# A two-layer vision tower with routed experts: loads split at 64 rows, low halves moved behind sums, weights converted in twelve pieces

### What does this kernel compute?

```
h = patches @ W + b, class token in front, + positions
h = h + attention0(layernorm(h))      # 16 heads, causal, relative bias
h = h + shared_ffn(layernorm(h)) + sum over the 2 chosen of 7 experts: weight * expert(layernorm(h))
h = h + attention1(layernorm(h))      # 16 heads, causal
n = layernorm(h)
h = h + (silu(n @ (w_gate/127).T) * (n @ (w_up/127).T)) @ (w_down/127).T   # int32 weights, hidden 768
```

### Which lines change?

Each group's load becomes two, of partitions 0 to 63 and 64 to 73. The lower half of layer 1's qkv weights is made ahead of the first two sums, that of the out weights behind the first three products with the head mask, in both layers. ScalarE converts the FFN's weights in twelve pieces, four in each of turns 0, 5 (`late`) and 6 (`near`), and GpSimd makes their lower halves in the last turn, ahead of its last `lower_out`.

```diff
             def load_routed(g, b):
-                sp.dma_start(yg[b], rows).then_inc(s_gat[b], 16)
+                sp.dma_start(yg[b][0:R64], rows[0:R64]).then_inc(s_gat[b], 16)
+                sp.dma_start(yg[b][R64:W2], rows[R64:W2]).then_inc(s_gat[b], 16)
...
             def attention(l):
-                pool.wait_ge(s_upper, 2 * l + 2)
+                pool.wait_ge(s_upper, 2 * l + 1)
                 pool.tensor_tensor(qkv_p[1], (qkv_w, qkv_w1)[l], qkv_p[0].bitcast(F32), ALU.subtract).then_inc(s_lower, 1)
-                pool.tensor_tensor(out_p[1], (out_w, out_w1)[l], out_p[0].bitcast(F32), ALU.subtract).then_inc(s_lower, 1)
+                if l == 1:
+                    sum_routed(0, 0, 0)
+                    sum_routed(1, 1, 0)
...
                 km(a, 0, 2)
+                pool.wait_ge(s_upper, 2 * l + 2)
+                pool.tensor_tensor(out_p[1], (out_w, out_w1)[l], out_p[0].bitcast(F32), ALU.subtract).then_inc(s_lower, 1)
                 if l == 1:
                     sum_routed(2, 0, 1)
...
                         lower_out(a, g - 1, 1 - b)
                     if X.last:
+                        if l == 1:
+                            lower_ffn()
                         return
...
+                def lower_ffn():
+                    pool.wait_ge(C.h, 2 * GROUPS)
+                    pool.wait_ge(s_upper, 8)
+                    pool.tensor_tensor(gu1_lo, gu1_w, gu1_hi.bitcast(F32), ALU.subtract).then_inc(s_lower, 1)
+                    pool.wait_ge(s_upper, 10)
+                    pool.tensor_tensor(dn1_lo, dn1_w, dn1_hi.bitcast(F32), ALU.subtract).then_inc(s_lower, 1)
...
                 lower_out(a, GROUPS - 1, 1)
-                if l == 1:
-
-                    pool.wait_ge(C.h, 2 * GROUPS)
-                    for k, (w, (upper, lower)) in enumerate(((gu1_w, gu1_p), (dn1_w, dn1_p))):
-                        pool.wait_ge(s_upper, 5 + k)
-                        pool.tensor_tensor(lower, w, upper.bitcast(F32), ALU.subtract).then_inc(s_lower, 1)
...
             stores()
-            sum_routed(0, 0, 0)
-            sum_routed(1, 1, 0)
             attention(1)
...
+                def ffn_weights(k):
+                    piece = slice(k % 2 * I1, (k % 2 + 1) * I1)
+                    rows = slice(k % 2 * 3, (k % 2 + 1) * 3)
+                    c = k // 2 % 2
+                    if k == 0:
+                        act.wait_ge(s_w1, 32)
+                    if k < 4:
+                        act.activation(gu1_w[:, c, piece], gu1_i[:, c, piece], ACT.Copy, scale=SCALE1).then_inc(s_deq, 1)
+                    elif k < 8:
+                        act.wait_ge(s_deq, k - 3)
+                        act.activation(gu1_hi[:, c, piece], gu1_w[:, c, piece], ACT.Copy).then_inc(s_upper, 1)
+                    elif k < 10:
+                        act.activation(dn1_w[:, rows], dn1_i[:, rows], ACT.Copy, scale=SCALE1).then_inc(s_deq, 1)
+                    else:
+                        act.wait_ge(s_deq, k - 5)
+                        act.activation(dn1_hi[:, rows], dn1_w[:, rows], ACT.Copy).then_inc(s_upper, 1)
...
                     probs_t(n, 0)
-                    if X.first and l == 1:
-                        dequantise_gate_up()
+                    if l == 1 and X.weights is not None:
+                        ffn_weights(X.weights)
                     exps(n + 1, 1)
...
                 def out_proj(g, m, bk):
+                    pe.wait_ge(s_lower, 2 * l + 2)
                     pe.wait_ge(a.OTs, FREE + g + 1)
...
-                pe.wait_ge(s_lower, 2 * l + 2)
+                pe.wait_ge(s_lower, 2 * l + 1)
                 project(0, 0, 0, 2)
```

More of the change, by code:

```diff
@@ L267, in over_body @@
         def over_body(eng, l, step):
-            first, body, near, last = ORDERS[l]
+            first, body, late, near, last = ORDERS[l]
             step(0, 0, first)
@@ L274, in over_body @@
                     step(2 * i + k, k % 2, body)
-            step(GROUPS - 3, 1, body)
+            step(GROUPS - 3, 1, late)
             step(GROUPS - 2, 0, near)
@@ L434, in attention @@
                         step(2 * i + k, k % 2, body, i + 2 if l == 1 else None)
-                step(GROUPS - 3, 1, body, None)
+                step(GROUPS - 3, 1, late, None)
                 step(GROUPS - 2, 0, near, None)
@@ L487, in sum_routed @@
             def sum_routed(g, b, turn):
-                pool.wait_ge(s_gat[b], 16 * turn + 16)
+                pool.wait_ge(s_gat[b], 32 * turn + 32)
                 pool.tensor_tensor(yg[b][:, :, 0], yg[b][:, :, 0], yg[b][:, :, 1], ALU.add).then_inc(C.sum, 1)
@@ L673, in step @@
                     probs_t(n + 1, 1)
-                    if X.first and l == 1:
-                        upper_gate_up()
+                    if l == 1 and X.weights is not None:
+                        ffn_weights(X.weights + 1)
                     if not X.last:
@@ L684, in step @@
                     probs_t(n + 2, 2)
-                    if X.first and l == 1:
-                        dequantise_down()
+                    if l == 1 and X.weights is not None:
+                        ffn_weights(X.weights + 2)
                     exps(n + 3, 3)
@@ L693, in step @@
                     probs_t(n + 3, 3)
-                    if X.first and l == 1:
-                        upper_down()
+                    if l == 1 and X.weights is not None:
+                        ffn_weights(X.weights + 3)
                     if not X.last:
@@ L1641, with __init__ @@
 class Turn:
-    def __init__(self, absent, earlier=None, tail=(), comb=False, near=False):
+    def __init__(self, absent, earlier=None, tail=(), comb=False, near=False, weights=None):
         self.order = TENANTS + list(tail)
@@ L1648, in __init__ @@
         self.first, self.last = earlier is None, bool(tail)
-        self.comb, self.near = comb, near
+        self.comb, self.near, self.weights = comb, near, weights
     @staticmethod
@@ L1686, in orders @@
     merged = () if comb else ("comb0", "comb1")
-    first = Turn(merged + ("out0p", "out1p"), comb=comb)
+    first = Turn(merged + ("out0p", "out1p"), comb=comb, weights=0)
     body = Turn(merged, first, comb=comb)
     body.earlier = body
-    near = Turn(("comb0", "comb1"), body, near=True)
+    late = Turn(merged, body, comb=comb, weights=4)
+    near = Turn(("comb0", "comb1"), late, near=True, weights=8)
     last = Turn(("comb0", "comb1", "proj0", "proj1", "mean", "proj2", "proj3", "var", "proj4", "proj5"), near,
                 tail=("out0", "out1"))
-    return first, body, near, last
+    return first, body, late, near, last
 ORDERS = [orders(False), orders(True)]
```

### Where does the old version spend its time?

One profiled execution on the slowest core, in us unless ns is written; L12 is line 12 of the kernel. 1 busy time (PEld: TensorE's weight loads), 2 busy tenths in 40 slices (PEclk: granted clock), 3 DMA queues, 4 the chain that ended last, 5 costly groups with the idle time before them and its releaser, 6 DMA issues.

```text
span 1228.1 us, 28332 instructions
## 1 busy us (share of the span) xinstructions
PE 1070.6 (87%) x10404; PEld 904.6 (74%) x10405; DVE 628.7 (51%) x1174; ACT 616.5 (50%) x1035; POOL 391.6 (32%) x271
## 2 busy tenths in 40 slices
PE   5989799888979986999999999980579898969998
PEld 5877677766667665888888888870467777769998
DVE  3236577733323324666666666640156767724443
ACT  3446466644434432555555555540275556535554
POOL 2145345335333433122211122220444545341110
PEclk9989899989889987999999999995678999889999
DMA  6550000062111113010111110104100000000000
GB/s 224 193 219 3 4 2 3 3 281 52 21 20 20 20 20 94 31 34 32 32 34 34 34 33 31 34 26 107 51 25 30 32 1 2 3 1 21 20 10 31
DMA packets 30818, 57.45 MB, mean 47 GB/s; under 512 B 12892, under 2 KB 22314, under 8 KB 29588
## 3 DMA queue, kind: packets, MB, share of 16 engines
q1 hardware_dynamic: 16184, 44.06, 10.4%
q0 software_dynamic: 13328, 10.66, 3.2%
q10 hardware_dynamic: 1228, 1.60, 0.4%
HBM read 41.51 MB, written 14.67 MB: 46 GB/s over the span
## 4 chain that ended last, share of the span: by engine, by line
PE 56%; issue 11%; DVE 10%; POOL 10%; ACT 9%; DMA 3%; SPq 0%; DVEq 0%; ACTq 0%; POOLq 0%
PE ps L1189 19%; PE ps L1194 11%; PE ps L1196 9%; PE ps L1195 9%; POOL routed_in L454 7%; DVE Sb L846 5%; PE ps L1567 2%; DVE mx L841 2%; ACT RTs L618 2%; ACT vts L598 1%; DMA x_in<-in_xT_dram 1%; ACT RTs L616 1%; DMA yg<-routed_out 1%; POOL xn L388 1%; PE ps L1300 1%
## 5 line engine op out<-in xcount | busy, mean ns | idle before, releaser
L478 POOL DMA_INDIRECT routed_out<-yt,tile_to x43 | 65.4, 1521 | 289.5 <-DVE yt L1124 289.5
L1102 DVE TENSOR_TENSOR tile_w<-arena,tile_w 128x1408 fp32r<-128x1408 f32 x86 | 139.3, 1621 | 35.7 <-ACT tile_w L776 35.7
L1189 PE MATMUL ps<-arena,shared 128*128 x516 | 130.9, 395 | 1.0 <-ACT shared L772 1.0
L1194 PE MATMUL ps<-tile_w,xTs 128*128 128x352 f32 x344 | 120.1, 349 | 2.4 <-DVE xTs L1107 2.4
L776 ACT ACTIVATE tile_w<-arena 128x1408 fp32r x86 | 118.2, 1375 | 6.6 <-issue 6.6
L941 DVE TENSOR_TENSOR Hd<-Sg,ps 128x296 f32<-128x296 f32 x96 | 44.4, 462 | 146.4 <-ACT Sg L717 140.3
L765 ACT ACTIVATE shared<-ps 128x352 f32<-128x352 f32 x86 | 39.9, 463 | 145.8 <-PE ps L1196 141.4
L1196 PE MATMUL ps<-tile_w,xTs 128*128 128x352 f32 x344 | 112.0, 326 | 0.0
L1195 PE MATMUL ps<-tile_w,xTs 128*128 128x352 f32 x344 | 111.9, 325 | 0.0
L1189 PEld LDWEIGHTS ps<-arena,shared 128*128 128x128 f32 x516 | 90.8, 189 | 28.0 <-issue 15.6
L1189 PE MATMUL ps<-xn,shared 128*128 128x296 f32 x352 | 109.2, 457 | 0.0
(11 more groups left out here) (195 smaller groups left out, 2648.0 us busy)
## 6 DMA issues: line engine op xcount, KB each, us to landing
arena<-in_ew_dram SPq DMA_DIRECT2D x7, 2176.0 KB
x_in<-in_xT_dram SPq DMA_DIRECT2D x7, 888.0 KB, 4.9
xt<-routed_in SPq DMA_DIRECT2D x43, 129.0 KB, 2.0
yg<-routed_out SPq DMA_DIRECT2D x8, 592.0 KB
out_dram<-h SPq DMA_DIRECT2D x8, 296.0 KB, 2.7
routed_in<-zero_x SPq DMA_DIRECT2D x13, 129.0 KB, 10.5
gu_i<-in_gu_dram SPq DMA_DIRECT2D x1, 1536.0 KB, 21.5
shared<-in_gu_dram SPq DMA_DIRECT2D x1, 1408.0 KB, 7.5
```

The source lines that it names most:

```text
L478: pool.indirect_dma_start(ys, bass.IndirectOffsetOnAxis(tile_to[b][:, 0:1], 0), yt[b][:], None).then_inc(s_yt, 16)
L1102: dve.tensor_tensor(tile_w[half][1], gate_up_of(w, half), tile_w[half][0].bitcast(F32), ALU.subtract).then_inc(s.wl, 1)
L1189: return pe.matmul(out_, lhsT, rhs, start=start, stop=stop)
L1194: pe.matmul(out_, w[1], x[0], start=start, stop=False)
```

### What were the times without the change?

| | before |
|---|---|
| median of 3 runs (lowest to highest) | 1228.11 us (1226.44 to 1228.93) |
| the profiled execution: its time, its span | 1229.97 us, 1228.1 us |
| busy over the span: TensorE, VectorE, ScalarE, GpSimd | 87%, 51%, 50%, 32% |
| 829 to 879 us (results read back, layer 1 begins): TensorE busy, granted clock | 9.65 us of 50, 0.50 |
| 1067 to 1084 us (end of the last attention): the same | 9.74 us of 17, 0.87 |
| 1084 to 1100 us (start of the last FFN): the same | 11.20 us of 16, 0.79 |
| weights on ScalarE in turn 0: gate/up scaled, rounded; down scaled, rounded | 2.75, 2.75; 1.47, 1.47 us |
| lower halves for layer 1 on GpSimd: qkv, out | 3.43, 1.26 us |

### What happened to the run time?

Change in run time: -2.4%.

The changed kernel takes 1199.22 us (median of 4 runs, 1197.35 to 1202.07), the kernel before 1228.52 us beside it (1226.44 to 1231.0). The ratio is 0.9763 with a 95% interval of 0.9735 to 0.9791, so 26 to 33 us less.

A forecast was written before the change was run, and what follows sets the result against it. Two stretches of idle TensorE were taken to bound the kernel: reading back the experts' results (22 us to gain) and the end of attention (6 us). With the other terms cancelling, 28 us gave 1200 us, range 1193 to 1209.

The forecast's parts named there:

- The loads: Reading back the experts' results: split loads reach most DMA engines, second sum starts near 840.5 us, not 862.9, gaining 22 us.
- The rows' layout in memory: Rival at the group loads: row layout, not partition count, makes them slow; part of the 1231 us case, slower given 0.02.
- The lower half of the qkv weights: Before the first two sums: its 3.4 us of work fits ahead of them, under the load.
- The end of attention: Last turn: GpSimd's 10.1 us of conversions nearly fit its 12 us idle, giving back 6 us of TensorE's 7.2 us wait.
- The turns: Turns of attention: ScalarE's gain in turn 0, the out weights' delay and the eight pieces' cost cancel within a microsecond.
- turn 0's relief on ScalarE: Turn 0: ScalarE loses 5.5 us of 8.4 us of work, worth some 1.5 us.
- the later lower half of the out weights: Behind the first three products with the head mask: it delays the third sum by 1.3 us.
- the eight pieces in turns 5 and 6: Turns 5 and 6: pieces of about 0.7 us fall mostly into ScalarE's waits, costing 0.7 us.

### Why the prediction came out near, and where it was wrong

**The loads.** Held. The prediction took a load of 74 partitions to reach about two of sixteen DMA engines, and 64 and 10 to reach most of them, for 22 us. The second group's sum was to start 9.2 us after the queue takes up the first load, and started 9.4 us after it. This is the main cause of the outcome: with the split put into the kernel before and nothing else, it took 1206.73 us against 1227.16, a ratio of 0.9836 (0.98 to 0.9873), which is 20 of the 29 us; and from the last expert tile to the first product of layer 1 it took 29.8 us, against 51.6 before and 29.6 with the whole change. The cause is the number of partitions and not the number of transfers: cut into 37 and 37, the loads ran at 25 to 27 GB/s in place of 50, and the kernel took 1253.58 us in its one run. The rows' layout in memory, which the prediction held for the strongest way to the other side, was the same in all of these.

**The lower half of the qkv weights.** Held: it lies under the loads now, at no cost, but it had not been waited for before either, since the split alone reached 29.8 us without moving it, against 29.6.

**The end of attention.** The mechanism was right and a term of it wrong by its size. The prediction had 7.2 us of TensorE's wait come back and about 1 us lost to GpSimd and VectorE slowing each other. The wait did go: the stretch from the last turn to the FFN fell from 12.5 to 5.5 us. But one centring of scores on VectorE (the subtraction of the greatest one) took 6.09 us in place of 0.76, shut out by a 6.68 us conversion on GpSimd, and ScalarE's exponentials waited 6.40 us for it, TensorE's transposes 6.0 us for these, so that the turn grew from 14.5 to 20.2 us. The loss was 5.7 us, not 1, and the two stretches together gave 1.3 us in place of 6. With GpSimd's conversions put back behind the turn, every centring took 0.76 or 0.77 us and both stretches together 25.9 us, against 25.7; with the conversions cut into eleven instructions where they stand, the centrings took 1.4 us and the turn 14.6 us.

**The turns.** The prediction had turn 0's relief on ScalarE, the later lower half of the out weights and the eight pieces in turns 5 and 6 cancel within a microsecond; turns 0 to 6 got 5.5 us shorter in the profiled executions. The pieces in turns 5 and 6 were put down as a cost of 0.7 us and gave about 1.5: with them one centring in each of these turns no longer falls on a GpSimd instruction (0.76 or 0.77 in place of 1.98 and 2.01 us). With the weights converted in four whole instructions in turn 0 again, both centrings took 1.99 and 2.01 us, and turns 5 and 6 were 2.7 us longer than in the changed kernel (1.5 us longer in the kernel before). That each piece, ahead of the exponentials on ScalarE, sets the next centring back by as much as is needed for this is argued from the order of the code.

Turn 0's terms can be compared only where the clock agrees, in single executions: at 0.81 it took 42.5 us with the four whole instructions and 41.9 with the pieces, 0.6 us of relief where 1.5 was forecast, and with the split alone, at 0.80, it took 40.4, so that the new order of the lower halves seems to have cost some 2 us where 1.3 was forecast. With the whole change it took 40.3 us at 0.88.

The other 4 us are not shown to be the change's. Turn 1 took 23.3 to 23.5 us in all four kernels with the new order of attention's lower halves, also in the one with the four whole instructions, and 25.4 and 25.3 us in the kernel before and with the split alone; but each of the four had a turn of 25.5 to 25.7 us further on. In these six kernels turns 1 to 4 took 23.3 to 23.5 us at a granted clock of 0.96 to 1.00, and 24.2 to 25.7 us at 0.89 to 0.95. Whether the new order shortens turn 1 was not tried by itself.

**The sum.** 1200 us was forecast and 1199.22 measured, but two misses of opposite sign stand in it: some 5 us too much at the end of attention, and some 5 us too little in the turns. That these cancel is luck. Of the 29 us, 20 are the split's, about 1.5 the pieces' in turns 5 and 6, and 1.3 the end of attention's by the profiled executions; some 6 us are not shown to be any part's.

### What carries over to other kernels?

Where a transfer's rate is a small share of what its neighbours on the same queue reach, look at its count of partitions first, and try a cut whose larger part is a multiple of sixteen: with 64 and 10 partitions the first load's way from its issue to the sum took 6 us, where with 74 it took 14.6. Not any cut will do: 37 and 37 made the kernel 26 us slower, and other counts were not tried. Work moved into another engine's idle time is not free if the two engines shut each other out: GpSimd idled for 12 us in the last turn, and one long instruction there cost VectorE 5.3 us on the path. A long GpSimd instruction that must stand beside VectorE's tensor-tensor work is better cut into short ones, and what that brings is to be read in the stage and in the total, since the second need not follow.

### What did the runs show of the hardware that was not expected?

- A shut-out engine shows no idle time: the profile charges the wait to the VectorE instruction itself (6.09 us for work of 0.76 us), and its busy time in the last turn rose from 10.1 to 15.4 us. Mean durations of a group hide this; the two ends of the overlapping instructions show it.
- VectorE does not always come in between two GpSimd instructions. In the kernel before, a centring (0.77 us where nothing hinders it) began at 953.34 us while GpSimd summed a group's rows (951.92 to 954.29); the product with the head mask followed at 954.25 for 1.18 us, and the centring ended only at 956.06, 0.6 us after that. When the conversions of the last turn were cut into eleven instructions it did come in between them (centrings of 1.37 and 1.38 us). What decides this was not tried.
- The same exclusion stands in turns 1 to 4 of both kernels, where the change leaves it: two centrings of each turn took about 2.0 and 2.6 to 2.8 us in place of 0.77. With the loads cut into 37 and 37 the sums came later, and two of these turns had no such centring (0.76 to 0.84 us); they took 22.7 us at a granted clock of 0.92 and 0.93, against 24.2 and 24.4 us at 0.92 in the kernel before. By these an estimate is 1.5 us a turn; no run takes them out by themselves.
- Loads that run at a low rate hold up the queue's own issues. Issuing the integer weights of gate and up took SyncE 10.02 us before, 0.36 us in the changed kernel, and single issues took up to 19.14 us with the loads cut into 37 and 37.
- The granted clock has short falls inside the turns, at places that differ between kernels whose turns 1 to 4 have the same code: the lowest of these turns was turn 4 in the changed kernel (0.89), turn 3 with GpSimd's conversions back behind the last turn (0.90) and turn 2 with them cut into eleven (0.89). In the kernel before, the first 3.8 us of turn 2 stood at 0.57 of full speed (near the 1.2 GHz level) and the rest at 0.99.
